# A graph stage of 32 rows: four loop passes made one straight run, with the comparisons of samples past the last left out

## The diff under test

The loop over four groups becomes one straight program of 32 rows: sample and tile numbers are constants, semaphores count on through the whole stage, and the pipeline goes on from one group's last layer-1 row to the next group's first layer-0 row. The drain, reset and barrier come once, at the end. Rows whose next-group sample would be past the last (`compares(r)` false) make no comparisons, signs or placements. The rest of the work per row is the same. Cut to its core:

```diff
-        graph_rows(nc, g, d, w, s, 0, first=True)
-        with nc.Fori(0, LAT // NS) as it:
-            graph_rows(nc, g, d, w, s, it)
+        graph_rows(nc, g, d, w, s, first=True)
+        graph_rows(nc, g, d, w, s)
...
-    runs = 2 * NS
+    runs = 2 * LAT
     NQ = runs * NB
     steps = NQ + NB
...
-        return r // runs * NS + r % NS
+        return r // (2 * NS) * NS + r % NS
+
+    def compares(r):
+
+        return not layer(r) and group(r) + NS < LAT
 
     def places(r, k):
 
-        if r < 2:
-            return [(2 + r, i) for i in range(3 * k, 3 * k + 3 if k < NB - 1 else UNITS)]
         if layer(r):
-            x, half = divmod(r - NS, 2)
-            return [(x, UNITS // 2 * half + i) for i in (range(2 * k, 2 * k + 2) if k < 2 else (k + 2,))]
-        return []
+            n, half = (group(r) // NS + 1) * NS + r % NS // 2, r % 2
+            some = [UNITS // 2 * half + i for i in (range(2 * k, 2 * k + 2) if k < 2 else (k + 2,))]
+        else:
+            n = group(r) + 2 if r % NS < 2 else LAT
+            some = range(3 * k, 3 * k + 3 if k < NB - 1 else UNITS)
+        return [(n, i) for i in some] if n < LAT else []
...
-                load_table(sp, d, w.rk[:, x % 2], (it * NS + NS + x) & (LAT - 1), table_sem(x))
+                load_table(sp, d, w.rk[:, x % 2], NS + x, table_sem(x))
...
-                if not layer(r):
+                if compares(r):
                     for i in rank_at.get(k, ()):
-                        take_sign(r, i)
-                if k == 2:
+                        take_sign(group(r), i)
+                if k == 2 and r + 1 < runs:
                     keep_raw(r + 1)
...
-            def compare(x, i):
+            def compare(r, i):
+                x = group(r)
                 u = UNITS * x + i
                 if i == 0:
                     pe.wait_ge(table_sem(x), 16 * METHODS * (x // 2 + 1))
+                    if r:
+                        pe.wait_ge(s.sorted, r)
...
-                    if not layer(r):
+                    if compares(r):
                         for i in rank_at.get(k, ()):
                             compare(r, i)
```

More of the change, by code:

```diff
@@ L455, in load_table @@
         sp.dma_start(flat(table[HD * m:HD * m + RK_ROWS]).bitcast(F32),
-                     d.ranktab[bass.ds(b * METHODS + m, 1), :].rearrange("a (k n) -> (a k) n", k=RK_ROWS)).then_inc(sem, 16)
+                     d.ranktab[b * METHODS + m:b * METHODS + m + 1, :].rearrange("a (k n) -> (a k) n", k=RK_ROWS)).then_inc(sem, 16)
 def key_differences(pe, out, table, i):
@@ L547, in first_ranks, with graph_rows @@
         release(nc, s)
-def graph_rows(nc, g, d, w, s, it, first=False):
-    runs = 2 * NS
+def graph_rows(nc, g, d, w, s, first=False):
+    runs = 2 * LAT
     NQ = runs * NB
@@ L568, in group, with second @@
     def group(r):
-        return r // runs * NS + r % NS
+        return r // (2 * NS) * NS + r % NS
+    def second(n):
+        return n // NS * 2 * NS + NS + n % NS
+    def compares(r):
+        return not layer(r) and group(r) + NS < LAT
     def places(r, k):
-        if r < 2:
-            return [(2 + r, i) for i in range(3 * k, 3 * k + 3 if k < NB - 1 else UNITS)]
         if layer(r):
-            x, half = divmod(r - NS, 2)
-            return [(x, UNITS // 2 * half + i) for i in (range(2 * k, 2 * k + 2) if k < 2 else (k + 2,))]
-        return []
+            n, half = (group(r) // NS + 1) * NS + r % NS // 2, r % 2
[4 more added lines that the diff above has]
+        return [(n, i) for i in some] if n < LAT else []
     def variances(r):
@@ L622, in held @@
     def held(q):
-        return q - NS * NB
+        r, k = divmod(q, NB)
+        return group(r) * NB + k
     def table_sem(x):
@@ L632, in store_rows @@
                 sp.wait_ge(s.out, j + 1)
-                sp.dma_start(d.xatt[bass.ds(it * (NS * TOK) + j * TOK, TOK), :], w.o32[:, :]).then_inc(s.stored, 16)
+                sp.dma_start(d.xatt[j * TOK:(j + 1) * TOK, :], w.o32[:, :]).then_inc(s.stored, 16)
             def load_features(j):
-                tile = 0 if first else (it + j // NT) & (NT - 1)
                 for c in range(NCH):
                     sp.dma_start(w.feat0[C_IN * c:C_IN * (c + 1), j % NS, :],
-                                 g.xn[C_IN * (j % NT):C_IN * (j % NT + 1), bass.ds(tile, 1), P * c:P * (c + 1)]
-                                 .rearrange("p a n -> p (a n)")).then_inc(s.feat, 16)
+                                 g.xn[C_IN * (j % NT):C_IN * (j % NT + 1), j // NT, P * c:P * (c + 1)]).then_inc(s.feat, 16)
             def load_ranks(x):
@@ L671, in _ @@
                 set_apart(step + 2)
[L672 to L679, removed]
+                if k == 3 and r + 1 < runs and compares(r + 1):
+                    load_ranks(group(r + 1))
+                if k == 1 and 2 <= r <= runs and layer(r - 2):
+                    j = group(r - 2)
+                    store_rows(j)
+                    if j + NS < LAT:
+                        load_features(j + NS)
+            store_rows(LAT - 1)
+            sp.wait_ge(s.stored, 16 * LAT)
         @block.gpsimd
@@ L722, in split @@
                 if layer(r):
-                    pool.wait_ge(s.turned, r % NS + 1)
+                    pool.wait_ge(s.turned, group(r) + 1)
                     src = w.fn[:, r % 2]
                 else:
-                    at = ((it * NS + group(r)) & (LAT - 1)) * C_IN
-                    src = g.xnT[:, :, bass.ds(at, C_IN)]
+                    src = g.xnT[:, :, group(r) * C_IN:(group(r) + 1) * C_IN]
                 for p in range(3):
@@ L758, in _ @@
                 if k == 0:
[L759 to L764, removed]
+                    if r + 1 < runs:
+                        split(r + 1)
+                    for n, _ in places(r, k)[:1]:
+                        if n >= NS:
+                            pool.wait_ge(s.gathered, second(n - NS))
+                            pool.wait_ge(s.ranked, UNITS * (n - NS + 1))
+                for n, i in places(r, k):
+                    place(pool, g, w, s, n % NS, i)
         @block.scalar
@@ L801, in take_sign @@
                 act.activation(g.ps[:, 2 + u % 2, :], g.ps[:, 2 + u % 2, :], ACT.Sign,
-                               accum_out=w.rank[:, x, i:i + 1]).then_inc(s.ranked, 1)
+                               accum_out=w.rank[:, x % NS, i:i + 1]).then_inc(s.ranked, 1)
             def put_in_place(q):
@@ L831, in take_over @@
                     keep_values(q, n)
-                if not layer(r):
+                if compares(r):
                     for i in rank_at.get(k, ()):
-                        take_sign(r, i)
-                if k == 2:
+                        take_sign(group(r), i)
+                if k == 2 and r + 1 < runs:
                     keep_raw(r + 1)
-                if k == 3:
+                if k == 3 and r + 1 < runs:
                     keep_sorted(r + 1)
@@ L895, in gather_early @@
                 pe.wait_ge(s.parts, made(r))
[L896 to L899, removed]
+                if not layer(r) and group(r) >= 2:
+                    pe.wait_ge(s.perm, UNITS * (group(r) - 1))
                 if made(r) > 1:
                     pe.wait_ge(s.sorted, made(r) - 1)
-                if not first and r <= NS:
-                    pe.wait_ge(s.ranked, UNITS * (r - 1) + rank_at[0][-1] + 1)
+                if not first and compares(r - 1):
+                    pe.wait_ge(s.ranked, UNITS * group(r - 1) + rank_at[0][-1] + 1)
                 gather_some(r, range(GATHER_EARLY))
@@ L912, in gather_late @@
                     feat = w.feat0[:, x, :]
-                    pe.wait_ge(s.feat, 16 * NCH * (1 if first else NS if r == runs else NS - 1))
+                    pe.wait_ge(s.feat, 16 * NCH * (1 if first else group(r)))
                 for h in range(HEADS):
@@ L935, in compare @@
                 if i == rank_at[4][0]:
-                    pe.wait_ge(s.sorted, x + 1)
+                    pe.wait_ge(s.sorted, r + 1)
                 key_differences(pe, g.ps[:, 2 + u % 2, :], w.rk[:, x % 2], i).then_inc(s.diffed, 1)
@@ L1044, in _ @@
                         centre_term(r)
-                    if k == 1:
+                    if k == 1 and r + 1 < runs:
                         gather_early(r + 1)
-                    if k == 2:
+                    if k == 2 and r + 1 < runs:
                         gather_late(r + 1)
-                    if k == 3:
+                    if k == 3 and r + 1 < runs:
                         swap(r + 1)
@@ L1138, in moments @@
                 else:
-                    dve.wait_ge(s.squared, 2 * held((r + 1) * NB))
+                    dve.wait_ge(s.squared, 2 * (group(r) + 1) * NB)
                     link(dve.tensor_reduce(w.total[:, :, :], w.sums[:, r % 2], AX.X, ALU.add))
@@ L1167, in keep_turned @@
                 bank7()
-                if r >= 2:
-                    dve.wait_ge(s.parts, NS + r - 2)
+                if group(r) >= 2:
```

(3 more changed lines are left out.)

## The program it belongs to

```python
keys = [_morton_key(q), _morton_key(qt), _hilbert_key(q), _hilbert_key(qt)]
return [jnp.argsort(kk, axis=1) for kk in keys]      # four orders of 512 points
...
neigh = gather(feats, inds)                          # windows of k = 10 on each curve
gf = jnp.concatenate([jnp.broadcast_to(center, (B, N, k, C)), neigh - center], axis=-1)
...
scores = jnp.einsum('bihd,bjhd->bhij', qh, qh) / np.float32(np.sqrt(headdim))
attn = jax.nn.softmax(scores, axis=-1)
out = jnp.einsum('bhij,bjhd->bihd', attn, qh).reshape(B * N, k, total)
fused = out @ W_lin.T + b_lin
```

## Where the time went without the edit

| what | before |
|---|---|
| median of 3 runs | 3575.7 us (3573.66 to 3588.5) |
| profiled execution, its own time | 3581.01 us |
| profiled execution, span in the trace | 3578.9 us |
| instructions | 97911 |
| PE (TensorE) busy | 2859.4 us (80%) |
| DVE (VectorE) busy | 2407.1 us (67%) |
| ACT (ScalarE) busy | 1705.4 us (48%) |
| POOL (GpSimd) busy | 1636.9 us (46%) |
| mean granted TensorE clock | 0.829 of full speed |

### Profiler output for the unedited kernel

How to read it: one execution, slowest core, us unless ns; L and a number is a source line. 1 busy time by engine, 2 the same in 40 slices (tenths; PEclk the granted TensorE clock), 3 DMA queues, 4 the chain that set the end, 5 groups by cost and what they waited for, 6 DMA issues and landing times. The chain is left out here.

```text
span 3578.9 us, 97911 instructions
## 1 busy us (share of the span) xinstructions
PE 2859.4 (80%) x40312; PEld 1706.1 (48%) x40312; DVE 2407.1 (67%) x5131; ACT 1705.4 (48%) x3791; POOL 1636.9 (46%) x2077
## 2 busy tenths in 40 slices
PE   0068987688868989599874797999999999998556
PEld 0034566455644566345653343555555555553343
DVE  6558887588757878487873663777777777762452
ACT  0046666466646666366651343555555555552210
POOL 1038464666539465574640413555565555540000
PEclk6557888688867788777876899999999999999756
DMA  0101111111101111111100301000000000002001
GB/s 25 32 22 43 40 36 28 35 46 37 34 24 42 41 37 35 26 41 38 38 24 32 118 24 50 26 14 27 15 19 23 14 27 15 15 3 94 12 0 31
DMA packets 65746, 114.69 MB, mean 32 GB/s; under 512 B 21163, under 2 KB 29103, under 8 KB 61622
## 3 DMA queue, kind: packets, MB, share of 16 engines
q1 hardware_dynamic: 65270, 108.12, 10.8%
HBM read 50.48 MB, written 6.13 MB: 16 GB/s over the span
## 5 line engine op out<-in xcount | busy, mean ns | idle before, releaser
L698 POOL TENSOR_TENSOR a_x<-a_sorted,a_centre 128x240 f16<-128x240 f32 (+1 forms) x768 | 433.2, 594 | 438.9 <-PE ps L980 405.3
L792 ACT COPY a_values<-ps 128x512 f32<-128x512 f32 (+2 forms) x528 | 283.0, 574 | 260.2 <-PE ps L980 258.2
L472 POOL TENSOR_SCALAR a_perm<-g_targets,a_rank 128x512 bf16<-128x512 f16 x256 | 403.2, 1583 | 0.3
L980 PE MATMUL ps<-a_wnei,a_x 128*32 128x128 f16 (+1 forms) x11008 | 327.4, 273 | 63.6 <-ACT a_values L792 58.8
L1820 POOL TENSOR_SCALAR at_pr<-at_pr,at_sum 128x544 f32<-128x544 f32 x128 | 210.2, 1642 | 334.3 <-DVE at_sum L2019 334.3
L997 PE MATMUL ps<-a_fullT,a_values 128*32 128x32 f32 (+1 forms) x11008 | 297.5, 230 | 67.8 <-DVE a_fullT L1102 64.3
L997 PEld LDWEIGHTS ps<-a_fullT,a_values 128*32 128x32 f32 (+1 forms) x11008 | 275.9, 146 | 126.6 <-DVE a_fullT L1102 73.4
L980 PEld LDWEIGHTS ps<-a_wnei,a_x 128*32 128x32 f16 x11008 | 244.4, 110 | 111.1 <-ACT a_values L792 87.2
L809 ACT ACTIVATE a_full<-a_e,g_own 128x320 f32<-128x320 f32 (+1 forms) x576 | 266.3, 531 | 16.4 <-DVE a_e L1093 14.3
L1080 DVE TENSOR_REDUCE a_e<-ps 128x160 f32<-128x480 f32 (+1 forms) x352 | 211.9, 637 | 79.1 <-PE ps L963 75.8
L1102 DVE STREAM_TRANSPOSE a_fullT<-a_full 128x1024 f32<-128x1024 f32 x192 | 217.8, 1134 | 38.3 <-ACT a_full L809 32.5
(11 more groups left out here) (480 smaller groups left out, 7296.5 us busy)
## 6 DMA issues: line engine op xcount, KB each, us to landing
a_apart<-a_x SPq DMA_DIRECT2D x768, 64.0 KB, 2.0
g_xn<-in_ctxT SPq DMA_DIRECT2D x16, 1024.0 KB, 4.8
pl_wq<-in_wq SPq DMA_DIRECT2D x8, 1024.0 KB, 6.4
po_wo<-in_wo SPq DMA_DIRECT2D x8, 1024.0 KB, 4.8
e_wb<-in_e_wb SPq DMA_DIRECT2D x2, 1024.0 KB
ca_wk<-in_wk SPq DMA_DIRECT2D x1, 2048.0 KB, 12.2
ca_wv<-in_wv SPq DMA_DIRECT2D x1, 2048.0 KB, 16.8
scratch_v_lat<-pl_vout SPq DMA_DIRECT2D x8, 256.0 KB, 2.4
```

Of the source, the lines that this page charges most:

```text
L472: eng.tensor_scalar(w.perm[:, x, m, c, :], g.targets[:, :], w.rank[:, x, i:i + 1], None, ALU.is_equal).then_inc(s.perm, 1)
L698: ins = pool.tensor_tensor(custom(x16, HD * U_MAX * h, [[HD, nu], [KNN, 3], [1, KNN]]), custom(window, F_COLS * h + at, [[3, nu], [1, 3], ...
L792: act.copy(w.values[:, q % 3, us[0] * cols:(us[-1] + 1) * cols], g.ps[:, 4 + i % 2, 0:len(us) * cols]).then_inc(s.vkept, 1)
L980: ins = pe.matmul(g.ps[HD * h:HD * (h + 1), 4 + i % 2, at:at + cols], w.x16[:, q % 2, h, u, :], w.wnei[l][:, part, h, :], start=(part == 0 ...
```

## Measured

The edit saved 3.6% of the run time.

The straight run took 3446.26 us (median of 4, 3442.79 to 3460.14) against 3577.61 us (3573.66 to 3588.5), a ratio of 0.9635 with a 95% interval of 0.9601 to 0.967: 131 us less.

A forecast was written before the change was run, and what follows sets the result against it. TensorE was taken to set the pace within a pass, VectorE close behind, with time lost around pass ends. 81 us for boundaries plus 25 for comparisons gave 106 us, 3575.7 - 106 = 3470 us, range 3430 to 3510.

The forecast's parts named there:

- three pass boundaries gone: Graph stage, between its four passes: the straight run removes three of four boundaries, 27 us each, 81 us.
- last pass's comparisons gone: Last pass's first-layer rows: dropping 64 comparisons, 128 matmuls with 50.2 us on TensorE, wins 25 us.
- the size of a boundary: Around a pass end, 590 to 680 us: 25 us of TensorE work lost in three stretches, taken as 27 us.
- Its pass of 405 us: Graph stage, about 240 to 1890 us: four passes of some 405 us each.
- The ceiling of 30 us: Last pass's first-layer rows: VectorE would need about 170 of the 200 us, so at most 30 us won.
- The 32 placements on GpSimd: Placements GpSimd no longer makes lie in rows where TensorE is the limit and bring nothing.
- The way to the other side: 28 rows behind the first four: late code, 10.21 us of issue in half, adds 143 us; slower 0.03.

## Afterwards

### Why the prediction was right in direction and range, and short in size

It forecast 3470 us, between 3430 and 3510; 3446.26 us came. Its two terms, each read from a run that changes one of them:

| term | forecast | measured |
|---|---|---|
| three pass boundaries gone | 81 us | 111 us, of which about 104 at the boundaries |
| last pass's comparisons gone | 25 us | about 21 us |

- **Main cause: the pipeline no longer drains and refills between groups.** With the boundaries gone and all comparisons kept, the kernel took 3468.18 us against 3578.77 us, 110.6 us less. Between the bursts of one kind of matmul that every row makes, the two traces place 35.5, 33.5 and 35.0 us of this at the three boundaries, and 7.3 us in the last row, where the cause is open. Of the 110.6 us, 20.3 us are what writing the four passes out as straight code gives by itself (3558.52 us), with drain and barrier kept. From there, leaving out the comparisons gave 3537.54 us, and the remaining 91.3 us to the straight run's 3446.26 us are drain, barrier and fill, about 30 us at each of three boundaries. At the first of them six waits of TensorE on single small steps, on the barrier and on the first transfer make up 24.3 us.
- **The step that failed is the size of a boundary.** The prediction took 25 us of missing TensorE busy time in three 30 us stretches and raised it to 27 us per boundary; it was 35 us by the time between the rows' bursts, and 37 (110.6 / 3) with the shorter last row counted in. Two things were missing. First, an ordinary stretch is not full either: it holds 25.65 busy us of 30, so 25.2 missing busy us are 25.2 x 30 / 25.65 = 29.5 us of time. Second, busy time in the hole ran slower: 16 score matmuls took 0.62 us behind the boundary and 0.41 us in the rows before the drain, and the granted clock of the three stretches was 0.94, 0.56 and 0.65 against 0.87. Weighting busy time by the clock, the stretches hold 18.6 + 5.3 + 14.7 = 38.5 where ordinary ones hold 3 x 22.3 = 66.9, which is 28.4 / 22.3 x 30 = 38 us. That is an estimate from one ordinary stretch; with the mean of the eleven stretches from 260 to 590 us (26.49 busy us, 21.75 weighted) the same two sums give 31 and 37 us. The measured 35 lies between them, and no run changes the clock alone, so its share is argued and not shown. The prediction had seen that part of the drain ran at a low clock, and gave it only 2 us. Its pass of 405 us is also a little short: the second and third pass took 412 and 417 us from first matmul to first matmul.
- **The comparisons came near their size, but the limit behind them was only half seen.** 50.2 us of TensorE work went away, and 21.9 us of time (with them put back the straight run took 3468.18 us; in the four passes written out they gave 21.0 us). As forecast, the next engine bounded the gain, and the forecast named VectorE alone. In the last group's layer-0 rows VectorE was busy 27.16 of 30 us without the comparisons, against 23.52 with them, while TensorE fell from 26.90 to 20.82. But from 1410 to 1470 us, where GpSimd places ranks, GpSimd was fuller (29.34 and 29.73 of 30), and TensorE waited most for transfers of what GpSimd writes (8.1 us, against 4.8 for VectorE's transposes). The very stretch from which the prediction read that TensorE sets the pace, at 25.65 of 30 us, shows GpSimd at 29.73. The ceiling of 30 us came from that stretch too, with VectorE at 25.42 of 30; over the 200 us to which it was applied, which begin inside a boundary, VectorE was busy 144.3 us and not 170. That 25 came so near to the measured 21 is in part luck.
- **The 32 placements on GpSimd brought nothing that can be seen,** as forecast: dropping comparisons and placements together gave 21.0 us in the separate passes, dropping the comparisons alone 21.9 us in the straight run. A few us either way would not be seen beside runs of one kernel that spread over 14 us (3530.32 to 3544.45).
- **Work does move, it does not vanish.** The time between the two rows' bursts around the first boundary fell by 40.2 us, and the time to the next burst rose by 5.2 us, since the old group's last steps are now done beside the new group's first rows.
- **The way to the other side did not occur.** Straight code four times as long could have arrived late. In the straight run from 246 to 1740 us no wait of TensorE exceeds 4.0 us, and what is put down to issue is small (total us, times, longest):

```profile
PE ps L1007 <- DVE a_fullT L1112: 69.9, 42, 4.0
...
PE ps L990 <- issue: 3.7, 8, 0.8
PE ps L1007 <- issue: 3.5, 6, 0.9
...
PE ps L898 <- issue: 1.6, 2, 1.2
```

What stays open: of the 20 us that straight code gave by itself (11 to 26 by the interval), the traces place about 13 in the three turns; the rest, if it is real, was not found. Nor is it known why the last row's end came 7 us earlier.

### What to carry to other kernels

A software pipeline that restarts at every loop pass pays its fill and drain every time: here about 30 us per restart in passes of 412 and 417 us, and about 4 us more for the loop's turn, though an ordinary row is limited by throughput. To size such a hole, look first at the time between two marks that every row has (86.8 us across the boundary, 39 to 52 elsewhere in the loop), and not at missing busy time alone: the boundary gave 35 us, where missing busy time read 25. Work taken from the busiest engine is worth only the distance to the next one: 50 us of TensorE work was worth about 21. A bound can be read beforehand from the busy shares of the other engines in the same rows, of all of them: here VectorE and, where it placed ranks, GpSimd.

### What the runs showed of the hardware

- A hardware loop's turn was not free, although inside the passes no wait of TensorE put down to issue exceeded 1.3 us: 6.61 us from the last store's issue to GpSimd's first instruction of the next pass, against 2.42 us across the same barrier in straight code.
- Four times as much straight code did not stall: the longest wait of TensorE put down to issue in the graph stage was 1.2 us, and all of them together were 9.7 us.
- The mean granted clock did not order the runs: of the straight run's four executions the one with the lowest mean (0.847) was the fastest, 3442.79 us, and one with 0.874 took 3446.90 us.
